# A context tile loaded to where its turned halves will lie, in two parts, with a new order of steps

**Profile.** The page is one execution under the profiler, slowest core; times in us unless marked ns, Lnnn a source line. Parts: engine busy times, 40 slices in busy tenths (PEclk is TensorE's granted clock), DMA queues, the critical chain, the costliest instruction groups (busy, mean ns, idle before and its releaser), DMA issues.

```text
span 1213.3 us, 35121 instructions
## 1 busy us (share of the span) xinstructions
PE 1074.7 (89%) x14761; PEld 845.6 (70%) x14761; DVE 1007.9 (83%) x2011; ACT 583.2 (48%) x1362; POOL 472.9 (39%) x473
## 2 busy tenths in 40 slices
PE   5997788889899999999998989999999999997764
PEld 2456577677768786878777777868687877885542
DVE  5899876879798988989897979797988989776564
ACT  1354475545445453646453544546353635453432
POOL 1242322444444444444443444544444444423210
PEclk9997899999999999999999999999999999998897
DMA  9387662250506050322223050505041322200000
GB/s 279 112 162 232 197 160 96 63 143 9 134 8 133 10 116 27 76 67 59 81 40 99 21 123 9 135 8 128 14 95 49 63 75 41 44 19 24 16 14 7
DMA packets 130693, 96.81 MB, mean 80 GB/s; under 512 B 99581, under 2 KB 99605, under 8 KB 129386
## 3 DMA queue, kind: packets, MB, share of 16 engines
q1 hardware_dynamic: 129984, 94.49, 30.8%
q10 hardware_dynamic: 554, 0.09, 0.1%
HBM read 67.13 MB, written 3.31 MB: 58 GB/s over the span
## 4 chain that ended last, share of the span: by engine, by line
DVE 42%; PE 22%; DMA 13%; issue 9%; POOL 7%; ACT 6%; SPq 0%; DVEq 0%; ACTq 0%; POOLq 0%
DMA xbig<-in_ctx 10%; PE psum L630 4%; DVE st L863 4%; PE psum L768 3%; DVE st L968 3%; DVE xtmp L985 3%; POOL xbig L1274 3%; DVE state L872 3%; DVE hbuf L1125 2%; PE psum L622 2%; DVE hat L869 2%; DVE state L1065 2%; DVE S L1020 2%; DVE st L1129 2%; ACT e L1221 2%
## 5 line engine op out<-in xcount | busy, mean ns | idle before, releaser
L1271 POOL TENSOR_TENSOR st<-st,const 100x1 f32<-100x1 f32 x176 | 115.5, 662 | 264.8 <-DVE st L866 264.6
L1274 POOL TENSOR_TENSOR xbig<-xtmp,xbig 128x512 f16<-128x512 f32 x96 | 129.6, 1356 | 108.6 <-ACT xbig L1241 108.6
L630 PE MATMUL psum<-w_M,S 128*100 128x512 f16 x576 | 140.1, 391 | 13.6 <-ACT S L1230 13.6
L630 PE MATMUL psum<-w_w,S 128*100 128x512 f16 x576 | 137.2, 385 | 3.7 <-ACT S L1237 3.7
L622 PE MATMUL psum<-S,w_A 128*128 128x100 f16 x2304 | 114.3, 208 | 12.1 <-ACT S L1209 12.1
L1221 ACT ACTIVATE e<-psum,st,const 128x100 f32<-128x100 f32 x288 | 120.7, 432 | 1.9 <-ACT st L1215 0.4
L622 PEld LDWEIGHTS psum<-S,w_A 128*128 128x128 f16 x2304 | 108.1, 98 | 17.9 <-issue 14.9
L744 PE MATMUL psum<-S,xbig 128*128 128x100 f16 x2304 | 110.6, 207 | 9.1 <-DMA xbig<-xbig 6.9
L744 PEld LDWEIGHTS psum<-S,xbig 128*128 128x128 f16 x2304 | 105.9, 97 | 14.2 <-issue 9.8
L768 PE MATMUL psum<-phi,xbig 128*128 128x100 f16 (+1 forms) x2304 | 114.5, 210 | 0.0
L630 PEld LDWEIGHTS psum<-w_M,S 128*100 128x100 f16 x576 | 70.1, 128 | 62.5 <-issue 19.8
(11 more groups left out here) (154 smaller groups left out, 2223.4 us busy)
## 6 DMA issues: line engine op xcount, KB each, us to landing
xbig<-in_ctx SPq DMA_DIRECT2D x16, 1280.0 KB
cond<-cond_b SPq DMA_DIRECT2D x48, 200.0 KB
hbuf<-in_L_ffn_w SPq DMA_DIRECT2D x8, 1024.0 KB, 5.3
row_fb<-in_L_ffn_w SPq DMA_DIRECT2D x8, 1024.0 KB, 5.7
state<-in_x SPq DMA_DIRECT2D x16, 200.0 KB
ffx<-in_x SPq DMA_DIRECT2D x16, 200.0 KB
out_x<-ffx SPq DMA_DIRECT2D x16, 200.0 KB
xbig<-in_ctx SPq DMA_DIRECT2D x16, 164.0 KB
```

The lines of the kernel that those rows point to most:

```text
L630: mm = pe.matmul(bank[0:K, :], s[:, c, :], W[w][:, a, c, :], start=(first and c == 0 and a == 0), stop=(not first and c == C - 1))
L1271: pool.tensor_tensor(dst[0:n, :], var, col(MHALF, n), ALU.pow).then_inc(sm[kind], 1)
L1274: return pool.tensor_tensor(dst, src, hi, ALU.subtract)
```

**Timings so far.**

| | before |
|---|---|
| median of 3 runs | 1213.42 us (1212.49 to 1214.36) |
| profiled execution | 1215.08 us, its span 1213.3 us |
| PE busy | 1074.7 us, 89% |
| PE weight loads busy | 845.6 us, 70% |
| DVE busy | 1007.9 us, 83% |
| ACT busy | 583.2 us, 48% |
| POOL busy | 472.9 us, 39% |
| chain that ended last | DVE 42%, PE 22%, DMA 13%, issue 9%, POOL 7%, ACT 6% |
| largest entry of the chain by line | DMA xbig<-in_ctx, 10% |

**Reference program.**

```python
x_in = _ln(ctx_1024, lnkv_g, lnkv_b)                 # 16 x 722 x 512
k, v = x_in @ wk + bk, x_in @ wv + bv
slots = q_mu + exp(q_logsig) * layernorm(x)          # 16 x 100 x 512
for _ in range(3):
    prev = slots
    q = _ln(slots, lnq_g, lnq_b) @ wq + bq
    logits = einsum("bnd,bkd->bnk", k, q) / 512 ** -0.5
    attn = softmax(logits, axis=-1) + 1e-8
    attn = attn / attn.sum(axis=1, keepdims=True)
    upd = einsum("bnk,bnd->bkd", attn, v)
    slots = upd @ wu + bu + prev
    h = _ln(slots, lnm_g, lnm_b) @ w1 + b1
    slots = gelu(h) @ w2 + b2 + slots
    slots = _ln(slots + cond[:, None, :], lnp_g, lnp_b)
x = x + slots
x = x + ffn(layernorm(x))      # 512 -> 2048 -> 512, int8-like activations, ternary weights, gelu
```

**Modification.** The raw context tile j is loaded into the half of the buffer that will hold the turned halves of the same tile j (the turned layout is now tile by tile), no longer under its own unturned halves. The load waits for the third round's logits of the batch that had the buffer (Lb), no longer for its product (Ub); x_hi, which writes the unturned halves, waits for that product. The load comes in two parts with a semaphore each: tiles 0 to 2, and tiles 3 to 5. The last tile is turned over 128 rows, not 96, so the zeros behind the turned columns are not set any more. All three lists of the order are new. In the period the load stood behind all six transposes and behind the third round's product; it now stands before five of the six transposes and before that product, and the feed-forward block lies at other places. The numbers in a step of the period are its index and its lag in batches.

```diff
 SLOT_LAG = [
...
-    ("x_T", 3, 0), ("f_load", 0, 3), ("plo", 2, 2), ("exp", 1, 1), ("x_T", 4, 0), ("f_x1", 0, 3), ("q_hi", 0, 0),
-    ("c_load", 0, 0), ("q_lo", 0, 0), ("f_s1", 0, 3), ("U", 2, 2), ("x_T", 5, 0), ("Ub", 2, 2), ("rc1", 1, 1),
...
-    ("plo", 1, 1), ("exp", 0, 0), ("x_load", 0, -1), ("s1a", 2, 2), ("rc1", 0, 0), ("rc2", 0, 0), ("f_q1", 0, 3),
-    ("U", 1, 1), ("s1b", 2, 2), ("pm", 0, 0), ("phi", 0, 0), ("x_bn", 0, -1), ("f_qa", 0, 3), ("x_bn", 1, -1),
...
+    ("f_T2o", 1, 4), ("q", 1, 1), ("x_load", 0, -1), ("r_q", 0, 0), ("f_T2", 2, 4), ("f_T2o", 2, 4), ("hat_q", 0, 0),
+    ("x_hi", 4, 0), ("qb", 1, 1), ("W2b", 2, 3), ("smax1", 2, 2), ("x_lo", 3, 0), ("q_hi", 1, 1), ("x_hat", 5, 0),
+    ("t1", 2, 3), ("x_lo", 4, 0), ("T_q", 0, 0), ("q_lo", 1, 1), ("t2", 2, 3), ("smax2", 2, 2), ("x_hi", 5, 0),
+    ("L", 1, 1), ("x_load", 1, -1), ("tq_hi", 0, 0), ("Lb", 1, 1), ("t3", 2, 3), ("f_q2", 3, 4), ("f_T2", 3, 4),
+    ("tq_lo", 0, 0), ("r_p", 2, 3), ("smax1", 1, 1), ("c_load", 1, 1), ("x_lo", 5, 0), ("lnp", 2, 3), ("exp", 2, 2),
+    ("f_T2o", 3, 4), ("q", 0, 0), ("rc1", 2, 2), ("x_T", 2, 0), ("beta", 2, 3), ("x_T", 1, 0), ("x_bn", 0, -1),
...
-    raw = [xbig[:, b * XW:b * XW + NT * D].rearrange("p (j d) -> p j d", j=NT) for b in range(NBUF)]
+    raw = [xbig[:, b * XW + NT * D:(b + 1) * XW].rearrange("p (j d) -> p j d", j=NT) for b in range(NBUF)]
     xn = [xbig[:, b * XW:b * XW + NT * D].bitcast(F16).rearrange("p (j q d) -> p j q d", j=NT, q=2)
           for b in range(NBUF)]
-    xT = [xbig[:, b * XW + NT * D:(b + 1) * XW].bitcast(F16).rearrange("p (q c n) -> p q c n", q=2, c=C)
+    xT = [xbig[:, b * XW + NT * D:(b + 1) * XW].bitcast(F16).rearrange("p (j q c n) -> p j q c n", j=NT, q=2, c=C)
           for b in range(NBUF)]
...
-    def x_loads(b):
-        return 32 * (b // NBUF + 1)
+    def x_loaded(eng, part, b):
+
+        eng.wait_ge(sm[f"x{'ab'[part]}_in{b % NBUF}"], 16 * (part + 1) * (b // NBUF + 1))
...
             elif kind == "x_load":
...
-                after(sp, "Ub", ROUNDS - 1, b - NBUF)
+                after(sp, "Lb", ROUNDS - 1, b - NBUF)
...
                 i = b % NBUF
-                sp.dma_start(raw[i][:, 0:NT - 1, :], src[0:full, :].rearrange("(j p) d -> p j d", p=P)).then_inc(sm[f"x_in{i}"], 16)
-                sp.dma_start(raw[i][0:TAIL, NT - 1, :], src[full:N, :]).then_inc(sm[f"x_in{i}"], 16)
+                half, full = NT // 2 * P, (NT - 1) * P
+                if l == 0:
+                    sp.dma_start(raw[i][:, 0:NT // 2, :], src[0:half, :].rearrange("(j p) d -> p j d", p=P)
+                                 ).then_inc(sm[f"xa_in{i}"], 16)
+                else:
+                    sp.dma_start(raw[i][:, NT // 2:NT - 1, :], src[half:full, :].rearrange("(j p) d -> p j d", p=P)
+                                 ).then_inc(sm[f"xb_in{i}"], 16)
+                    sp.dma_start(raw[i][0:TAIL, NT - 1, :], src[full:N, :]).then_inc(sm[f"xb_in{i}"], 16)
             elif kind == "x_T":
 
-                r, i = turned_rows(l), b % NBUF
+                i = b % NBUF
                 after(sp, "x_lo", l, b)
-                sp.dma_start_transpose(xT[i].rearrange("p q c n -> p (q c) n")[:, :, l * P:l * P + r],
-                                       xn[i][0:r, l, :, :].rearrange("p q d -> p (q d)")).then_inc(sm[f"xt_in{i}"], 16)
+                sp.dma_start_transpose(xT[i][:, l, :, :, :].rearrange("p q c n -> p (q c) n"),
+                                       xn[i][:, l, :, :].rearrange("p q d -> p (q d)")).then_inc(sm[f"xt_in{i}"], 16)
...
-                            mm = pe.matmul(scores[i][:, j // 3, (j % 3) * K:(j % 3 + 1) * K], x[:, a, c, j * P:(j + 1) * P],
+                            mm = pe.matmul(scores[i][:, j // 3, (j % 3) * K:(j % 3 + 1) * K], x[:, j, a, c, :],
...
             elif kind == "x_bn":
                 r, i = tile_rows(l), b % NBUF
-                dve.wait_ge(sm[f"x_in{i}"], x_loads(b))
+                x_loaded(dve, l // (NT // 2), b)
...
             elif kind == "x_hi":
                 r = tile_rows(l)
                 after(act, "x_hat", l, b)
+                after(act, "Ub", ROUNDS - 1, b - NBUF)
```

More of the change, by code:

```diff
@@ new lines @@
+    ("f_m", 2, 4), ("f_g", 3, 4), ("W2", 0, 1), ("W2b", 0, 1), ("tm_lo", 2, 3), ("hat_q", 2, 2), ("f_m", 3, 4),
+    ("t1", 0, 1), ("T_q", 2, 2), ("W1b", 2, 3), ("t2", 0, 1), ("f_sa", 0, 4), ("tq_hi", 2, 2), ("q", 2, 2),
+    ("gelu", 2, 3), ("t3", 0, 1), ("cond", 2, 3), ("x_T", 0, 0), ("f_sb", 0, 4), ("r_p", 0, 1), ("tq_lo", 2, 2),
+    ("f_sc", 0, 4), ("h_hi2", 2, 3), ("lnp", 0, 1), ("x_hi", 2, 0), ("f_rn", 0, 4), ("qb", 2, 2), ("beta", 0, 1),
+    ("f_q2", 0, 4), ("f_rn", 3, 4), ("W2", 2, 3), ("f_T2", 0, 4), ("q_hi", 2, 2), ("f_rn", 1, 4), ("sq1", 1, 1),
@@ new lines @@
+    ("c_load", 0, 0), ("un2", 1, 1), ("f_r", 0, 3), ("u_hi", 1, 1), ("U", 2, 2), ("rc1", 0, 0), ("Ub", 2, 2),
+    ("f_be", 0, 3), ("u_lo", 1, 1), ("f_q1", 0, 3), ("rc2", 0, 0), ("pm", 0, 0), ("un1", 2, 2), ("n_bn", 0, -1),
+    ("phi", 0, 0), ("WU", 1, 1), ("un2", 2, 2), ("n_ag", 0, -1), ("WUb", 1, 1), ("plo", 0, 0), ("f_qa", 0, 3),
+    ("f_qb", 0, 3), ("u_hi", 2, 2), ("U", 0, 0), ("x_hat", 0, -1), ("f_qc", 0, 3), ("s1a", 1, 1), ("f_qd", 0, 3),
+    ("Ub", 0, 0), ("u_lo", 2, 2), ("x_hi", 0, -1), ("WU", 2, 2), ("f_T", 0, 3), ("s1b", 1, 1), ("s1c", 1, 1),
@@ new lines @@
+    ("un1", 0, 0), ("WUb", 2, 2), ("f_To", 0, 3), ("un2", 0, 0), ("f1", 0, 3), ("u_hi", 0, 0), ("r_m", 1, 1),
+    ("hat_m", 1, 1), ("T_m", 1, 1), ("n_r", 0, -1), ("n_hat", 0, -1), ("x_hat", 1, -1), ("tm_hi", 1, 1),
+    ("s1a", 2, 2), ("WU", 0, 0), ("u_lo", 0, 0), ("f1o", 0, 3), ("x_lo", 0, -1), ("s1b", 2, 2), ("n_beta", 0, -1),
+    ("WUb", 0, 0), ("x_hat", 2, -1), ("tm_lo", 1, 1), ("cond", 1, 1), ("x_hi", 1, -1), ("s1a", 0, 0), ("W1", 1, 1),
+    ("s1b", 0, 0), ("c_load", 2, 2), ("s1c", 0, 0), ("r_m", 0, 0), ("f_g", 0, 3), ("s1c", 2, 2), ("W1b", 1, 1),
@@ new lines @@
+    ("h_br", ("k", 2), -1), ("h_R", "k", -1), ("n_load", 0, 0), ("h_br", ("q", 1), -1), ("n_load", 0, 1),
+    ("n_bn", 0, 1), ("cond2_set", 0, -1), ("h_br", ("k", 3), -1), ("h_br", ("q", 2), -1), ("n_ag", 0, 1),
+    ("h_sig", 0, -1), ("h_sc", ("k", 0), -1), ("n_r", 0, 1), ("h_sc", ("k", 1), -1), ("n_load", 0, 2), ("n_bn", 0, 2),
+    ("h_R", "q", -1), ("h_br", ("q", 3), -1), ("n_ag", 0, 2), ("h_sc", ("q", 0), -1), ("h_sc", ("q", 1), -1),
+    ("h_sc", ("q", 2), -1), ("h_sc", ("k", 2), -1), ("h_br", ("k", 4), -1), ("h_sc", ("k", 3), -1), ("n_hat", 0, 2),
@@ new lines @@
+    ("r_q", 0, 1), ("n_hat", 0, 0), ("h_T", ("q", 2), -1), ("x_load", 1, 0), ("h_sc", ("v", 0), -1),
+    ("h_Te", ("q", 2), -1), ("n_hat", 0, 3), ("h_T", ("k", 1), -1), ("sq1", 0, 2), ("h_Te", ("k", 0), -1),
+    ("h_T", ("q", 3), -1), ("hat_q", 0, 1), ("x_bn", 0, 0), ("x_bn", 1, 0), ("h_sc", ("v", 1), -1), ("n_r", 0, 0),
+    ("h_br", ("v", 4), -1), ("x_bn", 2, 0), ("x_ag", 0, 0), ("T_q", 0, 1), ("h_T", ("k", 2), -1), ("h_load", 2, -1),
+    ("h_Te", ("q", 3), -1), ("h_load", 3, -1), ("h_R", "1", -1), ("h_sc", ("v", 2), -1), ("h_amax", ("w2", 0), -1),
@@ new lines @@
+    ("tq_hi", 0, 1), ("n_beta", 0, 0), ("sq1", 0, 0), ("h_load", 4, -1), ("c_load", 0, 0), ("h_sc", ("v", 3), -1),
+    ("sq2", 0, 2), ("h_T", ("k", 3), -1), ("h_br", ("1", 0), -1), ("h_sc", ("1", 0), -1), ("h_amax", ("w2", 1), -1),
+    ("x_bn", 3, 0), ("sq2", 0, 0), ("x_bn", 4, 0), ("r_q", 0, 0), ("h_br", ("1", 1), -1), ("hat_q", 0, 0),
+    ("h_amax", ("w2", 2), -1), ("c_load", 1, 0), ("h_br", ("1", 2), -1), ("x_bn", 5, 0), ("n_beta", 0, 3),
+    ("h_br", ("1", 3), -1), ("r_q", 0, 2), ("x_ag", 1, 0), ("h_Te", ("k", 1), -1), ("h_Te", ("k", 2), -1),
@@ new lines @@
+    ("h_Te", ("k", 3), -1), ("h_A", 0, -1), ("h_sc", ("1", 1), -1), ("h_A", 1, -1), ("h_br", ("1", 4), -1),
+    ("tq_lo", 0, 1), ("x_r", 0, 0), ("h_add", "v", -1), ("h_amax", ("A", 0), -1), ("h_amax", ("w2", 3), -1),
+    ("h_amax", ("A", 1), -1), ("h_sc", ("1", 2), -1), ("x_hat", 0, 0), ("h_A", 2, -1), ("h_sc", ("1", 3), -1),
+    ("T_q", 0, 0), ("h_add", "1", -1), ("h_amax", ("A", 2), -1), ("h_amax", ("w1", 0), -1), ("x_hat", 1, 0),
+    ("h_amax", ("w1", 1), -1), ("x_hi", 0, 0), ("tq_hi", 0, 0), ("x_hi", 1, 0), ("tq_lo", 0, 0), ("x_lo", 0, 0),
@@ new lines @@
+    ("h_amax", ("w1", 2), -1), ("h_A", 3, -1), ("x_lo", 1, 0), ("h_amax", ("A", 3), -1), ("x_hat", 2, 0),
+    ("h_mx1", "A", -1), ("h_T", ("v", 0), -1), ("h_Te", ("v", 0), -1), ("h_mx1", "w2", -1), ("h_mxT", "A", -1),
+    ("h_T", ("v", 1), -1), ("h_amax", ("w1", 3), -1), ("h_mx2", "A", -1), ("x_hi", 2, 0), ("h_mxB", "A", -1),
+    ("h_Te", ("v", 1), -1), ("x_hat", 3, 0), ("x_lo", 2, 0), ("h_const", "A", -1), ("h_T", ("v", 2), -1),
[3 rows of a table added]
+    ("h_lo", ("A", 2), -1), ("h_mxB", "w1", -1), ("x_lo", 3, 0), ("x_hat", 4, 0), ("h_const", "w1", -1),
@@ new lines @@
+    ("h_M", 0, -1), ("h_mxT", "w2", -1), ("x_hat", 5, 0), ("h_hi", ("A", 3), -1), ("h_lo", ("A", 3), -1),
```

(85 more changed lines are left out.)

275 lines of the change are left out of this document (72 added, 203 removed), and 36 rows, old and new, of tables (FIRST_STEPS, LAST_STEPS).

**Estimate beforehand.** Pace was taken as set by PE's work plus a few us lost when a chain through DVE comes late. 1213.4 - 12 (DVE's load wait) + 3 (given back) = 1204 us, range 1190 to 1217 us.

**Outcome.** The edit cost 4.4% of the run time.

| | before | after |
|---|---|---|
| median | 1212.95 us (1209.79 to 1214.36, 4 runs) | 1266.53 us (1262.53 to 1268.27, 4 runs) |
| ratio, 95% interval | | 1.0441 [1.0409, 1.0473] |
| span of the profiled execution | 1213.3 us | 1265.1 us |
| PE busy | 1074.7 us | 1092.0 us |
| DVE busy | 1007.9 us | 1027.6 us |

A forecast was written before the change was run, and what follows sets the result against it.

The forecast's parts named there:

- The load's wait on DVE would go: Steady batches: DVE's 1.8 us wait for the context load vanishes; half, 0.9 us, counted over some 13 batches, 12 us gained.
- the start: First 60 us, PE idle 15.5 us: a new order can win or lose a few us; set to zero.
- What comes behind the load in the queue: Transposes queueing behind the early load; with the full-height tail tile and the later half-precision conversion, 3 us given back.
- two smaller things: Tail tile turned at full height, and half-precision conversion waiting for the old product; inside the 3 us given back.
- the strongest way to the other side: Load queued ahead of four or five transposes; first logits 1 to 2 us late beyond the gain, 1221 us; slower 0.22.

**Why the prediction was wrong.**

It forecast 1204 us and a gain; the change made the kernel slower by 4.4%, 1266.53 us against 1212.95 us.

**The main cause.** The new order of steps puts the load of the next batch's context, 1.4 MB, into SyncE's DMA queue ahead of five of the six transposes that this batch's first logits need. The transposes come late: PE waited 38.8 us for them in ten batches, 4.8 us before. After such a wait its granted clock was low, 0.59 in one batch, so the 48 matmuls behind it took 3.71 us there and not 2.30, and 3.62 to 4.16 us in nine of the ten batches. A batch took 68.9 us and not 65.3, and ten of them make 36 of the 52 us lost. It is shown from both sides. With the order of before and the rest of the change kept, the kernel took 1198.17 us; with nothing more than the load moved ahead of the third-last transpose in that order, it took 1256.02 us, with 41.0 us of waiting. With the changed order and loads of one row a tile it took 1196.07 us, with no such wait.

**The load's wait on DVE would go: right.** I took DVE's 1.8 us a batch as gone and counted half of it, over 13 batches, 12 us in all. With the old order kept, the wait did go from the list and a batch fell from 65.3 to 63.6 us, 1.7 us, nearly the whole wait. Ten batches gave 16.6 us, but the first store came 2.1 us later, and the whole kernel gained 13.2 us (1211.38 to 1198.17 us), close to the 12 us. That the total fits is in part luck: the share of the wait was taken too low, the number of batches too high and the start at nothing. I also took the 64 us of a stretch of the trace for a batch; by the stores a batch took 65.3 us, and from 314 to 958 us PE was busy for 605.88 of 644 us, which leaves 3.9 us a batch idle and not 2.6.

**What comes behind the load in the queue: the step that failed.** I gave back 3 us for the whole kernel, for transposes that queue behind the early load and two smaller things. The transposes alone cost more than that in every batch. That was the term to work out, from rows that I had: a load that takes 9.73 us on the chain, ahead of five transposes, with the logits waiting directly for the last one. I named this as the strongest way to the other side, with the logits late by 1 to 2 us a batch beyond what was won, and gave it 1221 us; over the same 13 batches that would be 13 to 26 us more, 1226 to 1239 us, so the sum of this rival came out too low as well. The mechanism was foreseen there, but in the forecast its size was wrong. Against a batch without the collision (63.0 us with one-row loads, 63.6 us with the old order) it costs 5.3 to 5.9 us a batch, over 50 us in ten, where 3 us stood for the whole kernel: 3.9 us of waiting on average and 1.5 us of slow clock. DVE waited 48.8 us for the logits that came late.

In the three batches read closely the transposes behind the load stood until it had landed, by an estimate from the 8.44 us that it takes with nothing behind it, and in its last 2 us the DMA engines were mostly free (share 0.13 at 49 GB/s from 535 to 537 us of the changed kernel). The first of them took 10.9 us to landing, against a median of 3.4 us before.

**The clock was left out.** The prediction had no term for it; its rows showed a granted clock of 1.00 in the steady part. A wait of PE that lets the clock fall costs more than its length: here 1.5 us on top of 3.9 in the mean of ten batches. A wait of 1.79 us left the clock up, and so did one of 3.33 us with the old order and the load ahead of the third-last transpose.

The Trainium skill, "TensorE: Matmul & The Clock Gate", section "HAM oscillation — how this bites in real kernels", describes such a wait on DMA that comes back in every step of a loop, with the clock falling each time; the trace agrees, with 0.59 behind the wait of one batch and 0.60 in the next, and a slow first pass in nine of ten batches.

**The new order as such.** I set the start at zero. The first store came 16.3 us later than before; with one-row loads from the fourth batch on it came 6.2 us later, so about 10 us of the 16 go with the bytes of the loads from the fourth batch on. PE waited 12.1 us for turned halves before that store, so the same collision is a likely cause, but with the loads in ACT's queue the first store came at 339.25 us, 21.3 us later than before: another queue does not bring this part back. The other 6 us were not isolated. In the trace the load of the second batch goes out at 69.10 us ahead of all six transposes of the first, which take 14.07 us to issue, and the first logits start at 92.94 us and not at 81.1; PE has other work until then and does not stand for the transposes, so the new order of its own steps is in it too. The steady part of the new order is not bad: with one-row loads it runs at 63.0 us a batch. But it rests on the load being early. With the load moved behind the transposes the kernel took 1280.78 us, because DVE, which has the next batch's row statistics in front of a step of this batch's logits, waited 64.0 us in nine batches. This order wants the load and the transposes at the same time, and the one is paid for with the other.

**Not the new layout.** That raw tiles lie under the turned halves, that the last tile is turned at full height and that x_hi waits for the old product cost nothing visible: with them and the old order the kernel was faster than before.

**What to carry to other kernels.**

A transfer that is not urgent, put ahead of urgent ones in the same DMA queue, can hold them up until it has landed, and so make the engine that needs them wait: here by 3.9 us a batch. Before moving a load forward, list what will stand behind it and when each is needed. An earlier condition for a load can be worth having even if its place in the queue stays: here, with the load cut in two parts, it removed all of DVE's waiting at the old place, behind the transposes. Where an order of steps is taken from measured durations, the durations of transfers hold only for the company that they were measured in.

**What the runs showed of the hardware.**

With the load ahead of the transposes the packets were under way for longer than with the load behind, for the same bytes. In the whole kernel the queue's packets were busy for 34.0% of 1265.1 us, 430 us, with the load ahead, and for 30.2% of 1282.7 us, 387 us, with the load behind the transposes; 95.54 MB both times. At least a part of it is packets that wait: from 532 to 534 us of the changed kernel the share of the 16 engines was 2.89, more than they can be at work. So a share of the DMA engines near or above 1 does not show that they are full; here 49 GB/s at 0.13 followed.

With the load behind the transposes it took 8.44 us from the issue of its last part to landing, and its last 3 us ran at 48 GB/s with a share of 0.13; which of its bytes these were stays open. The issue of a transpose, a median of 1.25 us in the kernel before, grew to 4.93 and 3.38 us for the first two behind the load. With the load in ACT's queue, and two of the five transposes sent ahead of it, the transposes still took up to 10.1 us to landing, yet PE's wait fell from 38.8 to 5.5 us. I had not expected that a load with 16.7 us of room would still make its followers late: with the load right behind the third round's logits in the old order a batch took 67.9 us against 63.6.
